# One 512-column and one 256-column matmul per block in the experts' second layer, with the halves added on VectorE

## What was changed

The high and low parts of `w2` lie side by side in one tile. For each block of layer two one matmul multiplies the high part of the hidden rows by both, 512 columns wide, and a second multiplies the low part of the hidden rows by the high part of `w2`, 256 columns wide. The low product so stands in the second half of the bank. ScalarE gates the first half as before; VectorE has one more operation per tile, which multiplies the second half by the gate and adds it to `y`, and TensorE now waits for that operation before it uses the bank again. The semaphores of each stage are allocated anew, those of the stage before are cleared by the sync engine's instructions at the start of the next, and the counts that the experts' stage took over from the edges' stage are gone.

```diff
+def clear_spent(s, sp):
+    for first, last in s.spent:
+        sp.sem_clear(range(first, last + 1))
+class Stage:
+    def __init__(self, nc, s):
+        self.nc, self.s, self.owned = nc, s, []
+    def sem(self, name, n=None):
+        if n is None:
+            self.owned.append(self.nc.alloc_semaphore(name=name))
+            return self.owned[-1]
+        return [self.sem(f"{name}{k}") for k in range(n)]
+    def __enter__(self):
+        self.s.sem = self.sem
+        return self
+    def __exit__(self, *failed):
+        for h in self.s.to_free:
+            self.nc.release_semaphore(h)
+        self.s.to_free = self.owned
+        self.s.spent = []
+        for n in sorted(h.num for h in self.owned):
+            if self.s.spent and self.s.spent[-1][1] == n - 1:
+                self.s.spent[-1][1] = n
+            else:
+                self.s.spent.append([n, n])
...
-        w2_high, w2_low = sb("w2_high", [P, FT, H], F32R), sb("w2_low", [P, FT, H], F32R)
+        w2_both = sb("w2_both", [P, FT, 2, H], F32R)
+        w2_high, w2_low = w2_both[:, :, 0, :], w2_both[:, :, 1, :]
...
-        ((w1h_ok, W1H), (w1l_ok, W1L), (w2h_ok, W2H), (w2l_ok, W2L), (xl_ok, XL), (hh_ok, HH), (hl_ok, HL),
-         (yg_ok, YG)) = s.spent
+        bank_read = sem("y_bank_read")
+        w1h_ok, w1l_ok, w2h_ok, w2l_ok = sem("w1_high_made"), sem("w1_low_made"), sem("w2_high_made"), sem("w2_low_made")
+        xl_ok, hh_ok, hl_ok, yg_ok = sem("xT_low_made"), sem("hT_high_made"), sem("hT_low_made"), sem("y_gated")
...
+                def second_layer(into, rows, part):
+                    for f in range(FT):
+                        nc.tensor.matmul(into[0:rows, :], hT_high[:, f, part], w2_both[:, f, :, :].rearrange("p a d -> p (a d)"),
+                                         start=f == 0, stop=False)
+                        last = nc.tensor.matmul(into[0:rows, 0:H], hT_low[:, f, part], w2_high[:, f, :],
+                                                start=False, stop=f == FT - 1)
+                    last.then_inc(y_mm, 1)
...
-                        pe.wait_ge(hl_ok, HL + e * Q + 2 + (FT if t * P + rows <= CUT else Q))
-                        pe.wait_ge(yg_ok, YG + e * CT + t + 1)
-                        three(s.bank[6 + t % 2][0:rows, 0:H],
-                              [((hT_high[:, f, part], hT_low[:, f, part]), (w2_high[:, f, :], w2_low[:, f, :]))
-                               for f in range(FT)], y_mm)
+                        pe.wait_ge(hl_ok, e * Q + 2 + (FT if t * P + rows <= CUT else Q))
+                        pe.wait_ge(bank_read, e * CT + t + 1)
+                        second_layer(s.bank[6 + t % 2], rows, part)
...
-                            nc.scalar.copy(w2_high[:, :, :], w2[:, :, :]).then_inc(w2h_ok, 1)
+                            nc.scalar.copy(w2_high, w2[:, :, :]).then_inc(w2h_ok, 1)
...
+                v.sem_inc(bank_read, 2)
...
                         yt = y[0:rows, t % 2, :]
-                        v.wait_ge(yg_ok, YG + e * CT + t + 3)
+                        v.wait_ge(yg_ok, e * CT + t + 3)
+                        v.scalar_tensor_tensor(out=yt, in0=s.bank[6 + t % 2][0:rows, H:2 * H], scalar=xg[0:rows, j, t, H:XW],
+                                               in1=yt, op0=ALU.mult, op1=ALU.add).then_inc(bank_read, 1)
+                        v.wait_ge(bank_read, e * CT + t + 3)
                         ch.then(v.scalar_tensor_tensor(out=yt, in0=b2b[0:rows, j, :], scalar=xg[0:rows, j, t, H:XW], in1=yt,
                                                        op0=ALU.mult, op1=ALU.add))
...
-                    g.tensor_tensor(w2_low[:, :, :], w2[:, :, :], w2_high[:, :, :].bitcast(F32), ALU.subtract).then_inc(w2l_ok, 1)
+                    g.tensor_tensor(w2_low, w2[:, :, :], w2_high.bitcast(F32), ALU.subtract).then_inc(w2l_ok, 1)
...
-                prepare(nc, s, a)
-                nodes(nc, s, a)
-            edges(nc, s, a)
-            gru(nc, s, a)
-        routing(nc, s, a)
-        experts(nc, s, a)
-        combine(nc, s, a)
+                with Stage(nc, s):
+                    prepare(nc, s, a)
+                with Stage(nc, s):
+                    nodes(nc, s, a)
+            with Stage(nc, s):
+                edges(nc, s, a)
+            with Stage(nc, s):
+                gru(nc, s, a)
+        with Stage(nc, s):
+            routing(nc, s, a)
+        with Stage(nc, s):
+            experts(nc, s, a)
+        with Stage(nc, s):
+            combine(nc, s, a)
 
```

More of the change, by code:

```diff
@@ L205, in _ @@
             def _(sp):
+                clear_spent(s, sp)
                 sp.dma_start(src_i[:, 0:EC], a.src[0:EC * P].rearrange("(p c) -> p c", p=P)).then_inc(edges_in, 16)
@@ L871, in edges @@
         low_ok, rl_ok = sem("low_parts_made"), sem("relu_low_made")
-        s.spent = ((t_tr, NG + 8), (t_ok, NG + 2), (low_ok, NG + 4), (rl_ok, NG), (h_mm, NG + 4), (h_ok, NG + 4),
-                   (s_mm, NG + 8), (oh_ok, NG + 8))
         TR_BANKS = (0, 1, 4, 5)
@@ L1529, in load @@
                     one = ds(e, 1)
-                    sp.wait_ge(w1l_ok, W1L + e)
+                    sp.wait_ge(w1l_ok, e)
                     sp.dma_start(w1[:, :, :], w1_v[one].rearrange("e p c f -> p (e c) f")).then_inc(w1_in, 16)
@@ L1536, in load @@
                     sp.dma_start(b2b[:, j, :], a.fb2[one].rearrange("e d -> (e d)").partition_broadcast(P)).then_inc(x_in[j], 16)
-                    sp.wait_ge(w2l_ok, W2L + e)
+                    sp.wait_ge(w2l_ok, e)
                     sp.dma_start(w2[:, :, :], w2_v[one].rearrange("e p k d -> p (e k) d")).then_inc(w2_in, 16)
@@ L1554, in transposes @@
                     rows = rows_of(t)
-                    pe.wait_ge(xl_ok, XL + e * CT + t + 1)
+                    pe.wait_ge(xl_ok, e * CT + t + 1)
                     for c in range(2):
@@ L1567, in three @@
                     last.then_inc(signal, 1)
+                def second_layer(into, rows, part):
[5 more added lines that the diff above has]
+                    last.then_inc(y_mm, 1)
                 def expert(e, j, turn, last):
-                    pe.wait_ge(xl_ok, XL + (e + 1) * CT + 2)
-                    pe.wait_ge(w1l_ok, W1L + e + 1)
+                    pe.wait_ge(xl_ok, (e + 1) * CT + 2)
+                    pe.wait_ge(w1l_ok, e + 1)
                     for q in range(Q):
@@ L1578, in expert @@
                                for c in range(2)], h_mm)
-                    pe.wait_ge(w2l_ok, W2L + e + 1)
+                    pe.wait_ge(w2l_ok, e + 1)
                     if not last:
@@ L1624, in expert @@
                         act.wait_ge(h_mm, e * Q + q + 1)
-                        act.wait_ge(hl_ok, HL + e * Q + 2 + max(0, q - 2))
+                        act.wait_ge(hl_ok, e * Q + 2 + max(0, q - 2))
                         nc.scalar.activation(hid[:, q % 3, 0:hi - lo], s.bank[2 + q % 4][:, 0:hi - lo], ACT.Relu,
@@ L1675, in expert @@
                         f, (lo, hi) = step(q)
-                        v.wait_ge(hh_ok, HH + e * Q + q + 1)
+                        v.wait_ge(hh_ok, e * Q + q + 1)
                         v.tensor_tensor(hT_low[:, f, lo:hi], hid[:, q % 3, 0:hi - lo], hT_high[:, f, lo:hi].bitcast(F32),
@@ L1709, in expert @@
                 def expert(e, j, turn, last):
-                    g.wait_ge(w2h_ok, W2H + e + 1)
-                    g.tensor_tensor(w2_low[:, :, :], w2[:, :, :], w2_high[:, :, :].bitcast(F32), ALU.subtract).then_inc(w2l_ok, 1)
+                    g.wait_ge(w2h_ok, e + 1)
+                    g.tensor_tensor(w2_low, w2[:, :, :], w2_high.bitcast(F32), ALU.subtract).then_inc(w2l_ok, 1)
                     if not last:
-                        g.wait_ge(w1h_ok, W1H + e + 2)
+                        g.wait_ge(w1h_ok, e + 2)
                         g.tensor_tensor(w1_low[:, :, :], w1[:, :, :], w1_high[:, :, :].bitcast(F32), ALU.subtract).then_inc(w1l_ok, 1)
@@ L1719, in expert @@
                                     y[0:rows, t % 2, :]).then_inc(y_st[t % 2], 16)
-                g.wait_ge(w1h_ok, W1H + 1)
+                g.wait_ge(w1h_ok, 1)
                 g.tensor_tensor(w1_low[:, :, :], w1[:, :, :], w1_high[:, :, :].bitcast(F32), ALU.subtract).then_inc(w1l_ok, 1)
@@ L1816, in build @@
         s = Shared()
-        s.sem = sem
+        s.spent, s.to_free = [], []
         s.carried = sem("waits_carried")
```

## The computation

```python
buf = jnp.zeros((E, C, D)).at[idx, pos_safe].set(x, mode='drop')
hmid = jax.nn.relu(jnp.einsum('ecd,edf->ecf', buf, w1) + b1[:, None, :])
ybuf = jnp.einsum('ecf,efd->ecd', hmid, w2) + b2[:, None, :]
y_tok = ybuf[idx, pos_g] * (prb * kept)[:, None]
y = jnp.nan_to_num(y_tok, nan=0.0, posinf=10000.0, neginf=-10000.0)
```

## The kernel as it stood

| | |
|---|---|
| time, median of 3 runs | 3490.22 us (3488.66 to 3490.51) |
| span of the profiled execution | 3491.4 us |
| PE busy | 2445.6 us (70%) |
| VectorE (DVE) busy | 2249.3 us (64%) |
| ScalarE (ACT) busy | 1244.4 us (36%) |
| GpSimd (POOL) busy | 1925.6 us (55%) |
| 3100 to 3200 us, within the experts: PE, DVE, ACT, POOL busy | 86.18, 72.96, 43.48, 25.46 us |
| the same 100 us: granted TensorE clock | 0.97 of full speed |

### Profiler output for the unedited kernel

How to read it: one execution, slowest core, us unless ns; L and a number is a source line. 1 busy time by engine, 2 the same in 40 slices (tenths; PEclk the granted TensorE clock), 3 DMA queues, 4 the chain that set the end, 5 groups by cost and what they waited for, 6 DMA issues and landing times. The chain is left out here.

```text
span 3491.4 us, 60146 instructions
## 1 busy us (share of the span) xinstructions
PE 2445.6 (70%) x13815; PEld 1815.8 (52%) x13816; DVE 2249.3 (64%) x5305; ACT 1244.4 (36%) x3191; POOL 1925.6 (55%) x1970
## 2 busy tenths in 40 slices
PE   1017767676336537999999999998799861888990
PEld 1003333333224326777777777777544461787880
DVE  8984444444203438888888888888566653776774
ACT  1002111111224324545444445544366511544440
POOL 0037777777776767777777777777400015222215
PEclk7558878778556658999999999999899855999995
DMA  9614444444324534444444444445844413222205
GB/s 352 220 37 147 132 133 137 137 131 135 89 80 126 152 112 111 129 131 129 131 132 128 132 131 130 132 130 126 92 127 133 159 46 114 75 72 76 74 29 151
DMA packets 405270, 430.80 MB, mean 123 GB/s; under 512 B 155961, under 2 KB 325717, under 8 KB 404199
## 3 DMA queue, kind: packets, MB, share of 16 engines
q1 hardware_dynamic: 326007, 260.48, 24.1%
q0 software_dynamic: 79216, 169.80, 18.2%
HBM read 289.83 MB, written 147.67 MB: 125 GB/s over the span
## 5 line engine op out<-in xcount | busy, mean ns | idle before, releaser
L912 POOL DMA_INDIRECT qg<-q_tab,eb x928 | 902.0, 972 | 308.6 <-issue 212.0
L437 POOL DMA_INDIRECT sorted_d<-ea,slot_i x830 | 804.5, 969 | 269.1 <-issue 236.1
L1049 DVE TENSOR_TENSOR hq<-bank,qg 128x512 f32<-128x512 f32 x464 | 319.6, 689 | 148.2 <-DMA qg<-q_tab,eb 83.8
L995 ACT ACTIVATE r_high<-hq 128x256 fp32r<-128x256 f32 x464 | 194.0, 418 | 604.8 <-DVE hq L1049 604.8
L941 PE MATMUL bank<-big_p,ohT 128*128 x1856 | 366.0, 279 | 0.0
L938 PE MATMUL bank<-w1c_high,eaT 128*128 128x256 f32 x928 | 339.8, 366 | 0.0
L927 PE MATMUL bank<-ident_r,onehots 128*128 128x128 f32 x928 | 262.9, 351 | 65.1 <-DVE onehots L1035 42.5
L427 DVE COPY ea<-dst_i 128x10 int32 (+1 forms) x83 | 14.9, 180 | 433.7 <-DMA sorted_d<-ea,slot_i 422.9
L954 PE MATMUL bank<-r_full,onehots 128*128 128x257 f32 x928 | 278.7, 382 | 0.0
L577 PE MATMUL bank<-fused_w,xnT 128*128 128x512 f32 x400 | 242.7, 763 | 35.0 <-ACT xnT L659 35.0
L939 PE MATMUL bank<-w1c_low,eaT 128*128 128x256 f32 x928 | 260.1, 280 | 0.0
(11 more groups left out here) (291 smaller groups left out, 6232.8 us busy)
## 6 DMA issues: line engine op xcount, KB each, us to landing
sorted_d<-big_s SPq DMA_DIRECT2D x116, 264.0 KB
eb<-sorted_d SPq DMA_DIRECT2D x116, 264.0 KB
ea<-in_edge_attr SPq DMA_DIRECT2D x83, 320.0 KB, 3.8
gh_d<-gh SPq DMA_DIRECT2D x50, 384.0 KB
ght<-gh_d SPq DMA_DIRECT2D x50, 384.0 KB, 3.0
w<-in_L_ffn_w SPq DMA_DIRECT2D x16, 1024.0 KB, 5.2
qg<-q_tab,eb POOLq DMA_INDIRECT x928
sorted_d<-ea,slot_i POOLq DMA_INDIRECT x830
```

The source lines that it names most:

```text
L437: g.indirect_dma_start(out=s.sorted_d, out_offset=OFF(ap=slot_i[:, h, j:j + 1], axis=0), in_=ea[:, h, j, :], in_offset=None).then_inc(scat ...
L912: g.indirect_dma_start(out=qg[:, q, j, :], out_offset=None, in_=s.q_tab, in_offset=OFF(ap=eb[:, c, n % LOAD, j, ED:ED + 1].bitcast(I32), a ...
L1049: v.tensor_tensor(hq[:, n % 4, :, :].rearrange("p j f -> p (j f)"), s.bank[2 + b][:, :], qg[:, q, :, :].rearrange("p j f -> p (j f)"), ALU ...
```

## Expected

VectorE and the ring of two `y` buffers were taken to bound layer two. 2.9 to 3.5 us per expert, 4.0 with tile 0, gave 23 to 32 us for eight, taken as 27: 3517 us, range 3503 to 3530 us.

## Timing with the edit

Slower: a run takes 0.64% more time than it did.

| | before | after |
|---|---|---|
| time, median of 4 runs | 3490.36 us | 3514.1 us (3512.95 to 3514.86) |
| ratio to before | 1 | 1.0064 (95%: 1.005 to 1.0078) |
| span of the profiled execution | 3491.4 us | 3513.1 us |
| of that, the experts' stage | 472.55 us | 493.15 us |
| from there to the end | 71.9 us | 71.9 us |

The account below looks back on a forecast made before the run.

Parts of the forecast that it names:

- VectorE bounds layer two and TensorE does not: Layer two: VectorE starts a tile every 3.32 us, TensorE needs 2.9 us; its saving is a few hundredths per tile, off the path.
- tile 0 hides the operation: Tile 0 of layer two: bias operation stretched to 3.98 us, read as GpSimd holding it up; added operation may be hidden there.
- tiles 1 to 3 cost 0.51 us each: Tiles 1 to 3 of layer two: VectorE's own order sets the pace, so 3 x 0.51 = 1.5 us per expert.
- tiles 4 to 7 lose 0.35 to 0.5 us each: Tiles 4 to 7 of layer two: the ring has a little slack, leaving a loss of 1.4 to 2.0 us.
- The ring of two `y` buffers: Behind VectorE in layer two: gating on ScalarE waits for the store of `y`; a little slack in tiles 4 to 7.
- the next layer one can't absorb the loss: Next layer one: ScalarE's fourth step waits for VectorE's low part, which stands behind tile 7, so the loss stays.
- eight experts are alike: Experts' stage: 2.9 to 3.5 us per expert, 4.0 with tile 0, taken for all eight as 23 to 32 us.
- the semaphores cost next to nothing: Start of stages: clears of semaphores should cost under 1 us in all.

## Looking back

### Why the prediction held in its direction, and where its sum was wrong

The change merges two of layer two's three matmuls per block into one of 512 columns and gives VectorE one more operation per tile, 64 in all; it made the kernel slower by 23.7 us (3490.36 to 3514.1). The forecast was 27 us slower, with a range of 13 to 40 us. The main cause is VectorE's added operation. In a set of runs in which the kernel before took 3488.8 us, the kernel with the matmuls alone put back to three of 256 columns took 3512.8 us; with the operation alone left out it took 3479.4 us; and with TensorE's part wholly as before and only an operation more on VectorE, which adds zero, it took 3518.5 us.

**That VectorE bounds layer two and TensorE does not: right, except in tile 1.** Before, VectorE started a tile every 3.0 to 3.3 us in most of tiles 3 to 7, while TensorE took 8 blocks of 0.35 us for one. The merged matmuls save 0.003 us per block (0.354 and 0.351 us), and 512 matmuls fewer left the time where it was (3514.1 and 3512.8 us, each against its own runs of before: 1.0064 and 1.0069, with intervals that overlap).

**That tile 0 hides the operation: right.** In tile 0 GpSimd subtracts `w1_low` for 4.59 us, and VectorE's bias operation, which reads both inputs from SBUF, took 3.98 us before and 3.46 us after the change, both times until 0.3 us after the end of that subtraction. In the last expert, which has no such subtraction beside it, the whole tile took 3.05 us before. The added operation reads the PSUM bank and `y`, ran in 0.47 us meanwhile, and tile 0 stayed at 7.16 us from start to start. The Trainium skill (SBUF — State Buffer, section "Who interferes with whom") says that a VectorE instruction with two SBUF inputs contends with a GpSimd instruction that reads SBUF. This trace agrees: an extra operation with both inputs in SBUF was stretched to 3.96 us in the same place, and the one with an input in PSUM was not.

**That tiles 1 to 3 cost 0.51 us each: right for tiles 2 and 3, wrong for tile 1.** In the fourth expert tile 2 went from 3.61 to 4.12 us and tile 3 from 3.03 to 3.55. Tile 1 ends in a wait of VectorE for tile 2, which comes from TensorE by way of ScalarE: 1.46 us before and 2.01 us after in one expert. VectorE releases that path when it empties the transposes' banks, ahead of tile 1's operations, so what is added to tile 1 runs beside it. Over seven experts tile 1 took 41.4 us before and 41.1 after, and VectorE's wait at its end 15.0 us before and 11.1 after: the 3.9 us that the waits lost are about the seven operations of 0.51 us that were added. With the operation made double in tiles 0 and 1 the time didn't rise (3510.9 us, 1.0055 of its own runs of before), and only the last expert, which has neither wait, took 0.5 us more for each. The forecast so counted some 3.6 us that tile 1 didn't cost. What else moves tile 1 is TensorE's clock, which was low behind TensorE's wait for VectorE. The same expert before and then after, in 4 us steps:

```profile
3110.00:3114.00 4.00, 3.83 (x22) 3.79 (x23) 3.53 (x11) 0.75 (x2) 0.56 (x1) 0.62 0.43 172
3114.00:3118.00 4.00, 4.00 (x37) 4.00 (x36) 2.22 (x7) 0.93 (x3) 0.54 (x1) 1.00 0.10 35
```

```profile
3114.00:3118.00 4.00, 3.13 (x11) 2.81 (x12) 3.59 (x10) 0.75 (x2) 0.56 (x1) 0.50 0.59 236
3118.00:3122.00 4.00, 4.00 (x20) 3.44 (x20) 1.81 (x6) 0.93 (x3) 0.54 (x1) 0.73 0.10 35
```

The column behind the five engines is the granted clock, where 0.50 is 1.2 GHz. Ahead of it TensorE had stood 3.6 us in both. In each of the seven experts, before and after, TensorE stood 3.5 to 3.6 us there and then ran blocks that took 0.64 us instead of 0.35: three of them where tile 1 took 5.2 us, seven or eight where it took 6.3 to 6.7 us. Why the low stretch is longer in one expert than in another is open.

**That tiles 4 to 7 lose 0.35 to 0.5 us each: the size was somewhat high.** The ring of two `y` buffers had made VectorE wait about 0.3 us in every other tile. These tiles went from 3.32 to 3.55 us, the others from 3.04 to 3.55. Together 1.1 to 1.6 us were lost in each of the first seven experts, 1.3 us on average, where 1.4 to 2.0 was said.

**That the next layer one can't absorb the loss: right.** None of it came back there: the eight layers one took 2.3 us more than before in all, which the forecast didn't have.

**That eight experts are alike: wrong.** The first seven lost 0.9 to 3.5 us in layer two, 2.3 us on average, and the last one 4.1 us, or 0.51 in each of its eight tiles, as nothing stands beside VectorE's order there.

**That the semaphores cost next to nothing: they saved time.** The forecast had only the clears, at under 1 us; these were not timed by themselves. The new allocation does away with offsets in the counts that are waited for. VectorE's loop body over two experts, counted without semaphore instructions, has 285 rows (instructions) with it instead of 291. Before, VectorE stood still at the two turns of this loop for 3.23 and 3.22 us. With the new allocation alone it did not, and the kernel took 3482.0 us beside 3488.8, ratio 0.9977 (0.9965 to 0.9989). Eight semaphore increments added to that body brought back stops of 2.94 and 2.6 us, and the ratio went to 1.0 (0.9987 to 1.0012). The added operation brings the body to 301 rows, and with it the stops: 2.63 and 2.5 us. So instructions more in the body bring the stops, whatever they do: none with the shortest body, and stops with 6, 8 and 16 instructions more. Whether it is the length itself or the place where the body ends was not told apart.

Why a longer body makes a stop is not shown by the runs. The Trainium skill (Runtime: NRT & Kernel Launch, section "Instruction fetch mechanics") says that an engine holds two blocks of instructions and that a taken branch to a target outside them waits for a fetch. The trace agrees as far as it goes: the stop stands behind the loop's branch, waits for nothing that the profile shows, and comes with a longer body. The fetch itself and the blocks' size are not seen in any run here.

**The sum.** The forecast had 27 us, and 23 at the least, for VectorE's order in layer two. Against the kernel before it was 20.0 us in the traces, 15.9 in seven experts and 4.1 in the last; most of what is missing is tile 1. The layers one took 2.3 us more, the turns of the loop 1.3 us less, and 0.3 us less passed ahead of the first layer one, which makes the stage's 20.6 us to within rounding. The medians are 23.7 us apart, so that some 3 us of the measured loss lie outside the stage or in the spread of single executions. That the net came near 27 us is in part luck.

The change as a whole hides a larger loss. Against the kernel with only the new allocation, the stage is 30.6 us longer: 18.3 us in layer two of seven experts, 3.7 in the last, 5.0 at the turns of the loop, 3.1 in the layers one, and 0.5 between. The new allocation alone saves 6.8 us in the medians and 10.0 us in the traced stage, and the longer body takes the saved stops back.

The layers one took about 20.9 or about 22.0 us. In one of 22.0 us the clock fell after TensorE had waited 2.47 us for ScalarE, and in one of 20.9 us, after a wait of 1.74 us, it did not (after, and then before):

```profile
3155.00:3159.00 4.00, 4.00 (x14) 3.31 (x13) 2.45 (x5) 3.88 (x9) 0.00 (x0) 0.67 0.31 109
```

```profile
3147.00:3151.00 4.00, 4.00 (x20) 3.38 (x19) 2.62 (x4) 4.00 (x9) 0.00 (x0) 1.00 0.24 85
```

Six of the eight are of the long kind after the change (21.8 to 22.1 us), four before and three with only the new allocation. Whether the change sets that, or whether it falls out so by chance, is open.

### What to carry to other kernels

An operation saved on one engine is worth nothing where another engine's order sets the pace, and an operation moved onto that engine costs its time from start to the dependent start, 0.51 us here, in each tile that has no other wait; where there was a wait of 0.3 us, only the rest of it. Go through the tiles one by one: beside a wait or a hold-up the same operation was free. Changes that seem to be bookkeeping, such as constants in wait counts, change the length of a loop body and can move a stop at its turn in or out, so time that part alone before judging the rest.

### What was not expected of the hardware

- VectorE stood still 2.5 to 3.2 us at each turn of a loop with a body of 291 or 301 instructions (semaphore instructions not counted), and of 285 with eight semaphore increments more, and not at all with 285; each time "issue" is given as the reason.
- An operation of VectorE with one input in PSUM ran in 0.47 us while GpSimd subtracted in SBUF, where one with both inputs in SBUF took up to 3.98 us.
- One matmul of 512 columns and one of 256 took as long together as three of 256: 0.351 and 0.354 us at the full clock.
- Behind a stand of 3.5 to 3.6 us TensorE ran three to eight blocks at half the clock, 0.64 us each instead of 0.35, and the number changed from expert to expert.
